# Second buffers for weight tiles and group inputs, and stores moved between DMA queues, in a transformer block on eight cores

## The chip, the cores and the metric

The kernel runs on the 8 cores of one Trainium2 chip, with the same program on each. The metric is the device time of the slowest core, in microseconds (us). Engines are named as in the profile: PE (matmul), DVE (vector), ACT (scalar), POOL (GpSimd), SP (sync, which only issues transfers here).

## The reference

The input is x of shape (4, 4096, 1024). Only what the kernel must compute is shown:

```python
def _weight_quant(w):                       # to -1, 0, 1 times a scale
    scale = 1.0 / jnp.clip(jnp.mean(jnp.abs(w)), 1e-05)
    return jnp.clip(jnp.round(w * scale), -1.0, 1.0) / scale
def _act_quant(x):                          # per row, 8 bits
    scale = 127.0 / jnp.clip(jnp.max(jnp.abs(x), axis=-1, keepdims=True), 1e-05)
    return jnp.clip(jnp.round(x * scale), -128.0, 127.0) / scale
def _bitlinear(x, w):
    return jnp.einsum('bsi,oi->bso', _act_quant(x), _weight_quant(w))
# attention: 16 heads of 64, q and k rotated by position, causal softmax, output projection
x = x + _layernorm(attention(_layernorm(x), wqkv, wo))
h = _layernorm(x)
gate = jax.nn.silu(_bitlinear(h, w_gate)); up = _bitlinear(h, w_up)   # 1024 -> 4096
x = x + _layernorm(_bitlinear(gate * up, w_down))                     # 4096 -> 1024
```

## The kernel before

Two cores share a batch element. Each computes K and V for all 4096 positions and the rest for its own 2048 rows, in tiles of 128 rows; four tiles are a group, or slot, of 512 rows. Every core also quantizes all three FFN weights for itself.

A helper class (Prog) keeps one list of instructions for each engine and writes the waits by hand. Each engine runs its list in order, so a wait holds all that stands behind it in that list. `emit` puts the waits (line 57 is the wait instruction), then a drain on DVE, POOL and ACT (line 65 and line 81 are drains), then the instruction. A drain also stands ahead of a DMA that POOL issues; SP has none. A DMA signals on a lane of a group of semaphores (LANES), taken in turn, and waits for the lane's transfer before. Unless told otherwise, DMAs of SP use sL (4 lanes), those of POOL sGD (2 lanes); stores use sO (2 lanes). "POOLq", "SPq" and the like in the profile are an engine's queue: its waits, drains and DMA issues.

The stages in order of time:

- **Tables and weight loads.** POOL loads wkv and wqq, casting to bf16, in 16 DMAs.
- **K/V stage.** A loop over 32 tiles of x (kb). A round: SP loads xin (two halves, used in turn); layer norm (`ln_chain`: DVE sum at L183, ACT Square at L186, small DVE steps, ACT Sqrt, DVE scaling at L208); 8 PE transposes; 32 matmuls; rotation on DVE; a copy of V into vc and vstg; 8 PE transposes; copies into kTc and kstg (L521). kTc and vc stay in SBUF for the first half of the heads; kstg and vstg are stored by SP to DRAM for the second half. Then each round appends seven steps of the weight loop, 193 in all, so rounds 0 to 27 have some.
  - *Measuring* (w1_step, 96 times): POOL loads a 128x1024 float32 tile into wst; ACT takes Abs with a sum (L398); POOL adds the sum into acc3 (L402).
  - Then once the thresholds (w_thr_step).
  - *Checking* (w2_step, 96 times): POOL loads the tile again into wst; two DVE instructions (L436, L441) compare it with the thresholds and write -1, 0 or 1 as bf16 into qb; POOL stores qb. wst and qb are single buffers.
- **Q stage.** The same for the 16 tiles of xq, without weight work.
- **Attention, heads 0 to 7.** Four slots with 8, 16, 24 and 32 key blocks. `attn_slot` loads a mask (SP, maskb, a single buffer, free after the last mask product at L680), then for four pairs of heads: QK matmuls into lp, Exp on ACT (L666), a mask product on DVE in the last 8 blocks, PV matmuls into cp, a reciprocal on DVE (L696), and ctxT. SP stores ctxT to DRAM (ctxA) after each slot.
- **Reload of K/V, attention, heads 8 to 15.** After each slot SP loads ctxA back and for each of four tiles PE does the output projection into cp; DVE and ACT do a layer norm, add xin (x1t), a second layer norm, and the row quantization (`act_quant_chain`, with a cast on POOL). SP stores x1t and the quantized row (xqq). SP's queue has the xin loads and these stores in the order of the tiles, and the next slot's mask load behind them.
- **Gate/up stage.** SP loads wgT and wuT by transposing DMAs, then for each group xqT (8 transposing DMAs, single buffer). For each tile DVE writes two scales, sgu (L884, L888); for 8 blocks of 512 columns PE does 16 matmuls, ACT the silu (L916), DVE the product into hbuf (L921). Then the row maximum (L929), and for each quarter `act_quant_chain` and a copy of qb into hqb (L948). After the fourth copy lp is free, and SP stores hqb.
- **Down stage.** SP loads wdT (32 transposing DMAs), then for each group hqT (32 transposing DMAs) and x1g (4 loads), both single buffers; for each tile PE does 64 matmuls, then layer norm, the sum (L1022) and the store by SP.

What sets the order around the change is thus the text's own order in each queue, and the waits given by hand.

Of the kernel before, what the change touches and what calls it, by code (L numbers as in the profile page):

```python
# [22 lines left out]
RC = 256.0  # L23
# [87 lines left out]
def build_nc():  # L111
# [115 lines left out]
    def act_quant_chain(src_ap, n, s_ap, dep_v):  # L227
# [12 lines left out]
        v3 = P.emit("vector", lambda e: e.tensor_scalar(  # L240
            qb_[:, 0:n], qt_[:, 0:n], RC, None, ALU.subtract), inc="sV")
# [45 lines left out]
    wst = sbA1("wst", [128, 1024], F32)  # L287
    cosk = sbA1("cosk", [128, NKB * 32], BF16)
# [84 lines left out]
    for c in range(8):  # L373
# [13 lines left out]
    wstate = {"abs": [0, 0], "ga": g_ones, "vq": [0, 0], "store": None,  # L387
              "thrb": 0, "i": 0}
    wsteps = []

    def w1_step(wh, wi, ai, fj):
        pa = 0
        wstate["i"] += 1
        wre = wh.ap().rearrange("(a p) f -> p a f", p=128)
        ld = P.dma("gpsimd", wst[:],
                   wre[:, ai, fj * 1024:(fj + 1) * 1024],
                   dep=[("sS", wstate["abs"][pa])])
        wstate["abs"][pa] = P.emit("scalar", lambda e, pa=pa: e.activation(  # L398
            sq[:], wst[:], AF.Abs,
            accum_out=stats[:, 8:9]),  # L400
            dep=[ld, ("sG", wstate["ga"])], inc="sS")
# [25 lines left out]
    def w2_step(wh, wq_out, wi, ai, fj):  # L427
        pa = 0
        wstate["i"] += 1
        wre = wh.ap().rearrange("(a p) f -> p a f", p=128)  # L430
        wqre = wq_out.ap().rearrange("(a p) f -> p a f", p=128)
        ld = P.dma("gpsimd", wst[:],
# [3 lines left out]
        P.emit("vector", lambda e, wi=wi, pa=pa: e.tensor_scalar(  # L436
            qd_[:, 0:1024], wst[:],
            nthr3[:, wi:wi + 1], None, ALU.is_le),
            dep=[ld, ("sV", wstate["thrb"]), wstate["store"]])
        wstate["vq"][pa] = P.emit("vector", lambda e, wi=wi, pa=pa:  # L440
                                  e.scalar_tensor_tensor(  # L441
                                      qb_[:, 0:1024],
                                      wst[:],
                                      thr3[:, wi:wi + 1], qd_[:, 0:1024],
                                      ALU.is_ge, ALU.subtract), inc="sV")
        wstate["store"] = P.dma("gpsimd",
                                wqre[:, ai, fj * 1024:(fj + 1) * 1024],
                                qb_[:, 0:1024], dep=[("sV", wstate["vq"][pa])],
                                sem="sGD")
# [28 lines left out]
    for kb in range(NKB):  # L478
# [15 lines left out]
        for ni in range(4):  # L494
            for c in range(8):
# [40 lines left out]
    p1_done_o = P.fence("sO")  # L536
# [51 lines left out]
    if PHASE_LIMIT <= 4:  # L588
# [17 lines left out]
                   + P.fence("sO") + P.fence("sL"))  # L606
# [151 lines left out]
    for s_ in range(4):  # L758
# [14 lines left out]
        for tq in range(4):  # L773
# [24 lines left out]
            if PHASE_LIMIT == 522:  # L798
# [37 lines left out]
    p2_done = P.fence("sO")  # L836
# [32 lines left out]
    hq_store = {}  # L869
    lpB_free = [("sS", 0)]  # L870
    silu_guard = {0: 0, 1: 0}
    for g in range(4):
        xl_toks = []
        for c in range(8):
            xl_toks.append(P.dmat("sync", xqT[:, c * 512:(c + 1) * 512],
                                  xqq_h.ap()[g * 512:(g + 1) * 512,
                                             c * 128:(c + 1) * 128],
                                  dep=wl_done
                                  if (g == 0 and c == 0) else []))
        xl_done = [(ln, max(t for l2, t in xl_toks if l2 == ln))  # L880
                   for ln in {ln for ln, _ in xl_toks}]
        for tl in range(4):
            ti = g * 4 + tl
            P.emit("vector", lambda e, ti=ti: e.tensor_tensor(  # L884
# [6 lines left out]
            h_written = {}  # L891
            for nci in range(8):
# [4 lines left out]
                for c in range(8):  # L897
                    matmul(lp[:, pa * 512:(pa + 1) * 512],
                           xqT[:, c * 512 + tl * 128:c * 512 + tl * 128 + 128],
# [5 lines left out]
                for c in range(8):  # L905
                    tgu = matmul(
                        lp[:, 1024 + pa * 512:1024 + (pa + 1) * 512],
                        xqT[:, c * 512 + tl * 128:c * 512 + tl * 128 + 128],
# [5 lines left out]
                if silu_guard[pa]:  # L914
# [5 lines left out]
                vh = P.emit("vector", lambda e, nci=nci, pa=pa:  # L920
                            e.scalar_tensor_tensor(  # L921
                                hbuf[:, nci * 512:(nci + 1) * 512],
# [6 lines left out]
            P.emit("vector", lambda e: e.reduce_max(  # L929
                stats[:, 9:10], hbuf[:], axis=AX, apply_absolute_value=True),  # L930
# [189 lines left out]
```

How the kernel before makes its waits and increments, by code:

```python
    def _w(self, eng, dep):  # L46
        for d in dep:
            if not d:
                continue
            sn, val = d
            if val <= 0:
                continue
            if self.waited[eng].get(sn, 0) >= val:
                continue
            self.waited[eng][sn] = val
            h = self.sem[sn][0]
            self.q[eng].append(lambda e, h=h, v=val: e.wait_ge(h, v))
            self.lastdrain[eng] = False
# [52 lines left out]
def build_nc():  # L111
# [468 lines left out]
                            out_ap=bass.AP(qT[s_], tq * 128,  # L580
                                           [[8 * 512, 128], [512, 8],
                                            [1, 128]]),
                            in_ap=bass.AP(tp, 0,
                                          [[1024, 128], [128, 8], [1, 128]]))
            tp_free_v = vq
    qT_done = P.val("sV")
    esA2.close()
    if PHASE_LIMIT <= 4:
        P._w("sync", P.fence("sO") + P.fence("sL") + P.fence("sGD"))
        P.emit("sync", lambda e: e.wait_ge(P.sem["sV"][0], P.val("sV")))
        return _finish(nc, P, es)
    esAtt = ExitStack()
    sbT = lambda name, shape, dt: esAtt.enter_context(
# [141 lines left out]
                           sem="sO")  # L735
        att["evac_extra"] = [ctxA_store]
    if PHASE_LIMIT <= 5:
        P._w("sync", P.fence("sO") + P.fence("sL") + P.fence("sGD"))
        P.emit("sync", lambda e: e.wait_ge(P.sem["sV"][0], P.val("sV")))
        P.emit("sync", lambda e: e.wait_ge(P.sem["sS"][0], P.val("sS")))
        P.emit("sync", lambda e: e.wait_ge(P.sem["sT"][0], P.val("sT")))
```

## Time and profile before

| | us |
|---|---|
| time, median of 3 runs (lowest, highest) | 6117.34 (6113.45, 6139.25) |
| profiled execution: its own time | 6114.71 |
| profiled execution: span of the slowest core (of all 8) | 6113.2 (6088.8 to 6113.2) |
| busy in the span: PE, PEld | 2253.9, 792.5 |
| busy in the span: DVE, ACT, POOL | 1985.2, 1140.5, 290.2 |
| HBM read, written | 178.40 MB, 73.47 MB |
| mean granted clock of the slowest core | 0.664 of full speed |

The stages begin at about these times of the span: weight loads 202, K/V 285, Q 2196, attention 2491, reload 3255, second attention 3282, gate/up weights 4428, gate/up tiles 4531, down weights 5569, down tiles 5673.

Busy times are sums over the span of one core. The time that an engine sits idle before an instruction stands in square brackets behind it, with what ended the idle stretch. PE's granted clock is given as a share of full speed: 1.00 is 2.4 GHz, 0.50 is 1.2 GHz.

### The profile page before, as it was taken

Reading aid. Unit: us, or ns where it says so; the run is one execution under the profiler, and the core shown is the slowest. Engines: PE = TensorE matmul, PEld = TensorE weight load, DVE = VectorE, ACT = ScalarE, POOL = GpSimd, SP = SyncE. Lnnn points to the kernel's source line nnn. Section 1 sums busy time; section 2 is a strip of 40 time slices with the busy share of each in tenths; the row PEclk is TensorE's granted clock in tenths of the full one; section 3 lists DMA queues with packets and bytes.
Section 4 is the critical chain, followed back from the end, with each engine's and each line's share of the span. In section 5 each row is a group of like instructions: output and inputs, shape, how many; then the busy total and the mean of one; then the engine's idle time right before and its main releaser. Section 6 shows DMA issues by size and latency. Waiting matters only on the chain.

```text
span 6113.2 us, 32252 instructions; the slowest of 8 cores (6088.8 to 6113.2 us)
## 1 busy us (share of the span) xinstructions
PE 2253.9 (37%) x8326; PEld 792.5 (13%) x8326; DVE 1985.2 (32%) x2908; ACT 1140.5 (19%) x1362; POOL 290.2 (5%) x557
## 2 busy tenths in 40 slices
PE   0022221111011234455664555556515434431455
PEld 0011110000000111111110111111102112210122
DVE  4222222322222344433223534342414443451122
ACT  1022110000000000245662152536200000000000
POOL 0111110000000000000000000000000000000000
PEclk9955555555555566667775575757567767766777
DMA  0333332222222110100002101010150000004222
GB/s 4 57 98 98 100 95 74 76 74 70 83 68 71 53 36 31 21 11 11 11 0 66 39 6 45 0 45 0 47 109 21 21 18 24 21 14 91 74 62 62
DMA packets 258582, 291.74 MB, mean 48 GB/s; under 512 B 196192, under 2 KB 204384, under 8 KB 254560
## 3 DMA queue, kind: packets, MB, share of 16 engines
q1 hardware_dynamic: 219488, 155.44, 9.2%
q0 software_dynamic: 38912, 134.24, 7.4%
q8 instruction: 70, 1.15, 0.1%
q14 instruction: 112, 0.92, 0.1%
HBM read 178.40 MB, written 73.47 MB: 41 GB/s over the span
## 4 chain that ended last, share of the span: by engine, by line
DVE 25%; PE 25%; DMA 15%; ACT 10%; issue 8%; SPq 5%; POOLq 4%; DVEq 3%; POOL 3%; ACTq 2%
PE lp L170 18%; ACT pt L666 8%; SPq L107 5%; POOLq L65 4%; DMA wst<-wd 4%; PE cp L170 4%; DMA wst<-wu 4%; DMA wst<-wg 4%; DVE den L696 3%; PE db L170 2%; DVEq L65 2%; DVE qb L441 2%; DVE qd L235 2%; DVE qt L237 2%; ACT sq L398 2%
## 5 line engine op out<-in xcount | busy, mean ns | idle before, releaser
L666 ACT ACTIVATE pt<-lp,cset 128x1024 bf16<-128x1024 f32 x640 | 770.5, 1204 | 681.8 <-PE lp L170 648.4
L216 PE MATMUL tp<-idn,xn 128*128 128x128 bf16 x384 | 48.6, 306 | 1714.1 <-DVE xn L208 1430.9
L170 PE MATMUL cp<-pt,vc 128*65 128x512 bf16 x1280 | 466.5, 452 | 347.0 <-DVE pt L680 164.1
L170 PE MATMUL lp<-wgT,xqT 128*128 128x512 bf16 x1024 | 266.0, 407 | 660.3 <-DVE sgu L888 660.3
L680 DVE TENSOR_TENSOR pt<-pt,maskb 128x1024 bf16<-128x1024 bf16 x256 | 177.1, 692 | 896.4 <-ACT pt L666 896.4
L170 PE MATMUL lp<-wdT,hqT 128*128 128x512 bf16 x1024 | 233.5, 391 | 337.1 <-DMA x1g<-x 318.8
L170 PE MATMUL lp<-qT,kTc 64*128 64x512 bf16 x1280 | 295.2, 468 | 159.6 <-DMA maskb<-masks 159.6
L170 PE MATMUL lp<-wkv,xnT 128*128 128x512 bf16 x1024 | 295.1, 460 | 31.6 <-DVE xnT L221 31.6
L436 DVE TENSOR_SCALAR qd<-wst,nthr 128x1024 f32<-128x1024 f32 x96 | 72.3, 753 | 657.9 <-DMA wst<-wd 234.4
L216 PEld LDWEIGHTS tp<-idn,xn 128*128 128x128 bf16 x384 | 37.2, 138 | 1724.8 <-issue 1724.8
L916 ACT ACTIVATE sq<-lp,sgu 128x512 f32<-128x512 f32 x128 | 87.9, 687 | 908.4 <-PE lp L170 908.3
L170 PE MATMUL cp<-woS,ctxT 64*128 64x512 bf16 x512 | 220.9, 628 | 82.6 <-DVE lns L178 49.9
L170 PE MATMUL lp<-wuT,xqT 128*128 128x512 bf16 x1024 | 246.8, 385 | 0.0
L205 ACT ACTIVATE stats<-stats 128x1 f32<-128x1 f32 x96 | 19.5, 203 | 1150.4 <-DVE stats L202 1150.3
L921 DVE SCALAR_TENSOR_TENSOR hbuf<-lp,sgu,sq 128x512 f32<-128x512 f32 x128 | 96.1, 751 | 408.2 <-ACT sq L916 408.2
L170 PE MATMUL db<-den,onesf 1*128 1x512 f32 x128 | 130.6, 1121 | 252.5 <-DVE den L696 219.6
L231 POOL CAST qi<-qt 128x1024 int32<-128x1024 f32 x80 | 83.2, 1040 | 2931.2 <-DVE qt L228 2931.2
L696 DVE RECIPROCAL den<-cp 1x1024 f32<-1x1024 f32 x32 | 209.8, 6555 | 34.2 <-PE cp L170 34.2
L170 PEld LDWEIGHTS lp<-wgT,xqT 128*128 128x128 bf16 x1024 | 104.3, 103 | 800.3 <-issue 694.8
L398 ACT ACTIVATE sq<-wst 128x1024 f32<-128x1024 f32 x96 | 101.4, 1056 | 557.8 <-DMA wst<-wg 236.1
L186 ACT ACTIVATE sq<-lns 128x1024 f32<-128x1024 f32 x32 | 33.8, 1057 | 802.4 <-DVE lns L178 802.4
L170 PEld LDWEIGHTS cp<-pt,vc 128*65 128x65 bf16 x1280 | 99.2, 119 | 594.5 <-issue 594.5
(132 smaller groups left out, 2470.7 us busy)
## 6 DMA issues: line engine op xcount, KB each, us to landing
wst<-wg POOLq DMA_DIRECT2D x64, 512.0 KB, 3.8
wst<-wu POOLq DMA_DIRECT2D x64, 512.0 KB, 3.8
wst<-wd POOLq DMA_DIRECT2D x64, 512.0 KB, 4.2
xin<-xkv SPq DMA_DIRECT2D x32, 512.0 KB, 4.0
xin<-xq SPq DMA_DIRECT2D x32, 512.0 KB, 3.6
hqs<-hqb SPq DMA_DIRECT2D x16, 1024.0 KB, 4.5
wgq<-qb POOLq DMA_DIRECT2D x32, 256.0 KB, 2.3
wuq<-qb POOLq DMA_DIRECT2D x32, 256.0 KB, 2.3
```

Source lines behind the costliest of these rows:

```text
L65: self.q[eng].append(lambda e: e.drain())
L107: return self._dma(eng, lambda e: e.dma_start_transpose(dst, src), dep, group=sem)
L170: lambda e: e.matmul(out, lhsT, rhs, start=start, stop=stop),
L235: P.emit("vector", lambda e: e.tensor_sub(qd_[:, 0:n], qt_[:, 0:n], qi_[:, 0:n]), dep=[("sG", g1)])
L237: P.emit("vector", lambda e: e.scalar_tensor_tensor(qt_[:, 0:n], qd_[:, 0:n], 0.5, qi_[:, 0:n], ALU.is_ge, ALU.add))
L398: wstate["abs"][pa] = P.emit("scalar", lambda e, pa=pa: e.activation(sq[:], wst[:], AF.Abs, accum_out=stats[:, 8:9]), dep=[ld, ("sG", wsta ...
L441: e.scalar_tensor_tensor(qb_[:, 0:1024], wst[:], thr3[:, wi:wi + 1], qd_[:, 0:1024], ALU.is_ge, ALU.subtract), inc="sV")
L666: sexp = P.emit("scalar", lambda e, pa=pa: e.activation(pt[:, pa * 1024:(pa + 1) * 1024], lp[:, pa * 1024:(pa + 1) * 1024], AF.Exp, bias=c ...
L680: e.tensor_tensor(o, o, m, ALU.mult),
L696: vden = P.emit("vector", lambda e: e.reciprocal(den[64:65, 0:1024], cp[64:65, 0:1024]), dep=[("sT", tdone)], inc="sV")
L916: ss = P.emit("scalar", lambda e, pa=pa: e.activation(sq[:, pa * 512:(pa + 1) * 512], lp[:, pa * 512:(pa + 1) * 512], AF.Silu, scale=sgu[: ...
L921: e.scalar_tensor_tensor(hbuf[:, nci * 512:(nci + 1) * 512], lp[:, 1024 + pa * 512:1024 + (pa + 1) * 512], sgu[:, 1:2], sq[:, pa * 512:(pa ...
```

## The change

1. **Weight loop.** A second input buffer (lns, free in this stage), a second place for the sum (stats column 13), a second intermediate (qt) and a second bf16 output (wqb2), used in turn. The Abs waits for the add of two steps before. The checking stores move from POOL to SP. sGD has 4 lanes.
2. **K/V stores** (kstg, vstg) and the **ctxA stores** move from SP to POOL, on lanes of their own (sGO).
3. **x1, xqq, hqs and out stores** move from SP to ACT (sSC, 4 lanes).
4. **Gate/up.** xqT and hbuf are doubled. The copy of qb into hqb goes; quarters are quantized into qb and hqb1 in turn and each is stored by itself. lp is free for the next tile after the last two products into hbuf. Each group's xqT load waits for the matmuls of two groups before.
5. **Down.** hqT and x1g are doubled, with the same kind of waits.

```diff
-    LANES = {"sL": 4, "sO": 2, "sGD": 2}
+    LANES = {"sL": 4, "sO": 2, "sGD": 4, "sGO": 2, "sSC": 4}
...
     def w1_step(wh, wi, ai, fj):
-        pa = 0
+        pa = wstate["i"] % 2
         wstate["i"] += 1
+        buf = wst if pa == 0 else lns
+        slot = 8 if pa == 0 else 13
         wre = wh.ap().rearrange("(a p) f -> p a f", p=128)
-        ld = P.dma("gpsimd", wst[:],
+        ld = P.dma("gpsimd", buf[:],
                    wre[:, ai, fj * 1024:(fj + 1) * 1024],
                    dep=[("sS", wstate["abs"][pa])])
...
+                accum_out=stats[:, slot:slot + 1]),
+            dep=[ld, ("sG", wstate["gah"][pa])], inc="sS")
+        wstate["gah"][pa] = wstate["ga"] = P.emit(
+            "gpsimd", lambda e, wi=wi, slot=slot: e.tensor_tensor(
+                acc3[:, wi:wi + 1], acc3[:, wi:wi + 1],
+                stats[:, slot:slot + 1], ALU.add),
+            dep=[("sS", wstate["abs"][pa]), ("sG", wstate["ga"])],
             inc="sG")
...
     def w2_step(wh, wq_out, wi, ai, fj):
-        pa = 0
+        pa = wstate["i"] % 2
         wstate["i"] += 1
+        buf = wst if pa == 0 else lns
+        mid = qd_ if pa == 0 else qt_
+        ob = qb_ if pa == 0 else wqb2
...
+        P.emit("vector", lambda e, wi=wi, buf=buf, mid=mid: e.tensor_scalar(
+            mid[:, 0:1024], buf[:],
             nthr3[:, wi:wi + 1], None, ALU.is_le),
-            dep=[ld, ("sV", wstate["thrb"]), wstate["store"]])
+            dep=[ld, ("sV", wstate["thrb"])])
...
+            dep=[wstate["store"][pa]], inc="sV")
+        wstate["store"][pa] = P.dma("sync",
+                                    wqre[:, ai, fj * 1024:(fj + 1) * 1024],
+                                    ob[:, 0:1024],
+                                    dep=[("sV", wstate["vq"][pa])],
+                                    sem="sO")
...
-        st_k_hist[kb] = P.dma("sync", kt2_h.ap()[:, kb * 512:(kb + 1) * 512],
+        st_k_hist[kb] = P.dma("gpsimd",
+                              kt2_h.ap()[:, kb * 512:(kb + 1) * 512],
                               kstg[:],
-                              dep=[("sV", v_k2)], sem="sO")
+                              dep=[("sV", v_k2)], sem="sGO")
...
-        ctxA_store = P.dma("sync", ctxA_h.ap()[:, s_ * 4096:(s_ + 1) * 4096],
+        ctxA_store = P.dma("gpsimd",
+                           ctxA_h.ap()[:, s_ * 4096:(s_ + 1) * 4096],
                            ctxT[0:64, 0:4096], dep=[("sV", P.val("sV"))],
-                           sem="sO")
+                           sem="sGO")
...
-            st_x1_prev = P.dma("sync",
+            st_x1_prev = P.dma("scalar",
                                x1_h.ap()[ti * 128:(ti + 1) * 128, :],
-                               x1t[:], dep=[("sV", v_x1)], sem="sO")
+                               x1t[:], dep=[("sV", v_x1)], sem="sSC")
...
-            st_xq_prev = P.dma("sync",
+            st_xq_prev = P.dma("scalar",
                                xqq_h.ap()[ti * 128:(ti + 1) * 128, :],
-                               qb_[:, 0:1024], dep=[("sV", vq)], sem="sO")
+                               qb_[:, 0:1024], dep=[("sV", vq)], sem="sSC")
...
-    xqT = sbB("xqT", [128, 8 * 512], BF16)
-    hbuf = sbB("hbuf", [128, 4096], F32)
-    hqb = sbB("hqb", [128, 4096], BF16)
+    xqT = sbB("xqT", [128, 2 * 8 * 512], BF16)
+    hbuf = sbB("hbuf", [128, 2 * 4096], F32)
+    hqb1 = sbB("hqb1", [128, 1024], BF16)
...
             for qh in range(4):
-                vq = act_quant_chain(hbuf[:, qh * 1024:(qh + 1) * 1024],
+                ob = qb_ if qh % 2 == 0 else hqb1
+                st_prev = (hq_st_hist.get((ti, qh - 2))
+                           if qh >= 2 else hq_st_hist.get((ti - 1, qh + 2)))
+                vq = act_quant_chain(hbuf[:, hb + qh * 1024:
+                                          hb + (qh + 1) * 1024],
                                      1024, stats[:, 12:13],
-                                     dep_v=[("sV", lastq),
-                                            hq_store.get(ti - 1)])
-                lastq = P.emit("vector", lambda e, qh=qh: e.tensor_copy(
-                    hqb[:, qh * 1024:(qh + 1) * 1024], qb_[:, 0:1024]),
-                    dep=[("sV", vq)], inc="sV")
-            lpB_free = [("sV", lastq)]
-            hq_store[ti] = P.dma("sync", hq_h.ap()[ti * 128:(ti + 1) * 128, :],
-                                 hqb[:], dep=[("sV", lastq)], sem="sO")
+                                     dep_v=[("sV", lastq), st_prev],
+                                     ob=ob)
+                hq_st_hist[(ti, qh)] = P.dma(
+                    "scalar",
+                    hq_h.ap()[ti * 128:(ti + 1) * 128,
+                              qh * 1024:(qh + 1) * 1024],
+                    ob[:, 0:1024], dep=[("sV", vq)], sem="sSC")
+                lastq = vq
+            lpB_free = [("sV", h_written[6]), ("sV", h_written[7])]
+        xq_free[g] = ("sT", tgu)
...
-    hqT = sbC("hqT", [128, 32 * 512], BF16)
-    x1g = sbC("x1g", [128, 4 * 1024], F32)
+    hqT = sbC("hqT", [128, 2 * 32 * 512], BF16)
+    x1g = sbC("x1g", [128, 2 * 4 * 1024], F32)
...
+        if g == 0:
+            hl_dep0 = wdl_done
+        elif g >= 2:
+            hl_dep0 = [hq_free[g - 2]]
+        else:
+            hl_dep0 = []
...
-            out_store[ti] = P.dma("sync",
+            out_store[ti] = P.dma("scalar",
                                   out_h.ap()[ti * 128:(ti + 1) * 128, :],
                                   outb[:, po * 1024:(po + 1) * 1024],
-                                  dep=[("sV", vfin)], sem="sO")
+                                  dep=[("sV", vfin)], sem="sSC")
```

The instructions that write sgu stay where they are: ahead of a tile's matmuls and behind the quantization of the tile before, in DVE's list. The K/V stores stay where they are in the text, ahead of the round's seven weight steps, and so do the xin loads, at the head of a round.

## Rows read from the trace of the kernel before

**Rows 1.** Windows, gate/up: us; busy us (instructions) by engine; clock, DMA share, GB/s.
```profile
4531.00:5565.00 1034.00, 473.27 (x2048) 206.32 (x2048) 455.80 (x542) 89.22 (x129) 66.58 (x64) 0.73 0.05 19
```
**Rows 2.** Chain in order of time, weight loads: start us, us, what.
```profile
212.61 4.87 POOLq L65
```
**Rows 3.** DMA issues: out<-in, queue, kind, count, KB each, median us to landing.
```profile
wuq<-qb POOLq DMA_DIRECT2D x32, 256.0 KB, 2.3
x<-x1t SPq DMA_DIRECT2D x16, 512.0 KB, 2.6
wkv<-wqkv POOLq DMA_DIRECT2D x8, 512.0 KB, 5.4
```
**Rows 4.** Timeline of POOL, measuring: start us, us, what, [idle before, its ender].
```profile
285.37 0.53 POOL L103 DMA_DIRECT2D wst<-wg  x1 [0.73 <-issue]
...
903.39 0.18 POOL L402 TENSOR_TENSOR acc<-acc,stats 128x1 f32<-128x1 f32 x1 [5.76 <-ACT sq L398]
904.14 0.57 POOL L103 DMA_DIRECT2D wst<-wd  x1 [0.57 <-issue]
```
**Rows 5.** Timeline of all engines, one checking step.
```profile
1374.74 0.54 POOL L103 DMA_DIRECT2D wst<-wu  x1 [2.32 <-issue]
1378.67 0.75 DVE L436 TENSOR_SCALAR qd<-wst,nthr 128x1024 f32<-128x1024 f32 x1 [7.58 <-DMA wst<-wu]
1379.50 1.28 DVE L441 SCALAR_TENSOR_TENSOR qb<-wst,thr,qd 128x1024 bf16<-128x1024 f32 x1
1381.57 0.54 POOL L103 DMA_DIRECT2D wuq<-qb  x1 [6.29 <-DVE qb L441]
1384.43 0.54 POOL L103 DMA_DIRECT2D wst<-wu  x1 [2.32 <-issue]
```
**Rows 6.** Chain in order of time: matmuls of K/V tiles 14 and 27, a load.
```profile
922.81 8.66 PE lp L170 x32
...
1824.15 5.09 DMA wst<-wd
...
2036.71 9.77 PE lp L170 x32
```
**Rows 7.** Timeline, a K/V tile beside the measuring pass: its Square and kstg copy.
```profile
733.94 1.06 ACT L186 ACTIVATE sq<-xin 128x1024 f32<-128x1024 f32 x1
...
756.37 0.42 DVE L521 COPY kstg<-tp 128x512 bf16<-128x512 bf16 x1
```
**Rows 8.** Timeline of DVE, a K/V tile without weight work.
```profile
2117.62 1.22 DVE L183 TENSOR_REDUCE stats<-xin 128x1 f32<-128x1024 f32 x1 [5.88 <-DMA xin<-xkv]
...
2139.34 0.42 DVE L521 COPY kstg<-tp 128x512 bf16<-128x512 bf16 x1
```
**Rows 9.** Timeline of PE, turn from the first to the second slot.
```profile
2631.74 1.03 PE L170 MATMUL lp<-qT,kTc 64*128 64x512 bf16 x4 [9.96 <-DMA maskb<-masks]
```
**Rows 10.** Timeline, turn of a slot in the second half.
```profile
3511.68 0.69 DVE L240 TENSOR_SCALAR qb<-qt 128x1024 bf16<-128x1024 f32 x1
3512.51 0.34 SPq L103 DMA_DIRECT2D xqq<-qb  x1
...
3519.16 1.28 ACT L666 ACT_TABLE_LOAD   x1 [15.71 <-PE lp L170]
```
**Rows 11.** Timeline of DVE, gate/up: a quarter's copy, and a turn of groups.
```profile
4759.42 0.43 DVE L948 COPY hqb<-qb 128x1024 bf16<-128x1024 bf16 x1 [0.15 <-DVE qb L240]
...
4792.10 0.16 DVE L884 TENSOR_TENSOR sgu<-sxinv,wmean 128x1 f32<-128x1 f32 x1 [13.27 <-DMA xqT<-xqq]
```
**Rows 12.** Timeline, down stage, a turn of groups.
```profile
5743.03 41.72 SPq L107 DMA_TRANSPOSE hqT<-hqs  x32
...
5794.87 5.62 PE L170 MATMUL lp<-wdT,hqT 128*128 128x512 bf16 x13 [59.05 <-DMA x1g<-x]
```
**Rows 13.** Windows, down stage: a later tile and the first of a group.
```profile
5690.00:5706.00 16.00, 13.97 (x64) 6.20 (x64) 5.78 (x10) 2.63 (x4) 0.00 (x0) 1.00 0.09 34
...
5794.00:5812.00 18.00, 16.62 (x64) 6.80 (x64) 0.35 (x1) 0.00 (x0) 0.00 (x0) 0.83 0.00 0
```

More of the change, by code:

```diff
@@ L867, in build_nc @@
                for ln in {ln for ln, _ in wl_toks}]
-    hq_store = {}
+    hq_st_hist = {}
     lpB_free = [("sS", 0)]
     silu_guard = {0: 0, 1: 0}
+    h_written = {}
+    xq_free = {}
     for g in range(4):
+        xo = (g % 2) * 4096
+        if g == 0:
+            xl_dep0 = wl_done
+        elif g >= 2:
+            xl_dep0 = [xq_free[g - 2]]
+        else:
+            xl_dep0 = []
         xl_toks = []
         for c in range(8):
-            xl_toks.append(P.dmat("sync", xqT[:, c * 512:(c + 1) * 512],
+            xl_toks.append(P.dmat("sync",
+                                  xqT[:, xo + c * 512:xo + (c + 1) * 512],
                                   xqq_h.ap()[g * 512:(g + 1) * 512,
                                              c * 128:(c + 1) * 128],
-                                  dep=wl_done
-                                  if (g == 0 and c == 0) else []))
+                                  dep=xl_dep0 if c == 0 else []))
         xl_done = [(ln, max(t for l2, t in xl_toks if l2 == ln))
@@ L898, in build_nc @@
                     matmul(lp[:, pa * 512:(pa + 1) * 512],
-                           xqT[:, c * 512 + tl * 128:c * 512 + tl * 128 + 128],
+                           xqT[:, xo + c * 512 + tl * 128:
+                               xo + c * 512 + tl * 128 + 128],
                            wgT[:, c * 4096 + nci * 512:
@@ L907, in build_nc @@
                         lp[:, 1024 + pa * 512:1024 + (pa + 1) * 512],
-                        xqT[:, c * 512 + tl * 128:c * 512 + tl * 128 + 128],
+                        xqT[:, xo + c * 512 + tl * 128:
+                            xo + c * 512 + tl * 128 + 128],
                         wuT[:, c * 4096 + nci * 512:
@@ L928, in build_nc @@
                 silu_guard[pa] = vh
-            P.emit("vector", lambda e: e.reduce_max(
-                stats[:, 9:10], hbuf[:], axis=AX, apply_absolute_value=True),
+            P.emit("vector", lambda e, hb=hb: e.reduce_max(
+                stats[:, 9:10], hbuf[:, hb:hb + 4096], axis=AX,
+                apply_absolute_value=True),
                 dep=[("sV", h_written[7])])
@@ L983, in build_nc @@
     lpC_free = [("sV", 0)]
+    hq_free = {}
+    xg_free = {}
     for g in range(4):
+        ho = (g % 2) * 16384
+        xgo = (g % 2) * 4096
+        if g == 0:
+            hl_dep0 = wdl_done
+        elif g >= 2:
+            hl_dep0 = [hq_free[g - 2]]
+        else:
+            hl_dep0 = []
         hl_toks = []
         for ic in range(32):
-            hl_toks.append(P.dmat("sync", hqT[:, ic * 512:(ic + 1) * 512],
+            hl_toks.append(P.dmat("sync",
+                                  hqT[:, ho + ic * 512:ho + (ic + 1) * 512],
                                   hq_h.ap()[g * 512:(g + 1) * 512,
                                             ic * 128:(ic + 1) * 128],
-                                  dep=wdl_done
-                                  if (g == 0 and ic == 0) else []))
+                                  dep=hl_dep0 if ic == 0 else []))
         hl_done = [(ln, max(t for l2, t in hl_toks if l2 == ln))
                    for ln in {ln for ln, _ in hl_toks}]
+        if g >= 2:
+            xg_dep0 = hl_done + [xg_free[g - 2]]
+        else:
+            xg_dep0 = hl_done
         xg_toks = []
@@ L996, in build_nc @@
             xg_toks.append(P.dma(
[L997 removed]
+                "sync", x1g[:, xgo + a_ * 1024:xgo + (a_ + 1) * 1024],
                 x1_h.ap()[g * 512 + a_ * 128:g * 512 + (a_ + 1) * 128, :],
[L999 removed]
+                dep=xg_dep0 if a_ == 0 else []))
         xg = [(ln, max(t for l2, t in xg_toks if l2 == ln))
@@ L1010, in build_nc @@
                         lp[:, ni * 512:(ni + 1) * 512],
-                        hqT[:, ic * 512 + tl * 128:
-                            ic * 512 + tl * 128 + 128],
+                        hqT[:, ho + ic * 512 + tl * 128:
+                            ho + ic * 512 + tl * 128 + 128],
                         wdT[:, ic * 1024 + ni * 512:
```

79 lines of the change are left out of this document (38 added, 41 removed).

## The prediction

> **What bounds the kernel now.** I read the windows by stage first, then the chain of work that ended last, then timelines around each place that the diff touches, then the queues' own waits. No engine is busy for even 40% of the span, so each stage is bound by waits between engines. In the gate/up stage PE is busy for 473 us and DVE for 456 us of 1034 [rows 1], and the two hardly overlap. In the K/V stage the weight loop on GpSimd's queue sets the pace: one load, one use, one hand-back at a time [rows 4 to 6]. In the down stage whole groups of tiles wait for loads [rows 12].
>
> One row decides much of what follows. GpSimd's queue drains before each instruction. After a load of wkv the chain shows 4.87 us in line 65, the drain, behind an issue of 0.53 us; together that is 5.40 us [rows 2], exactly the 5.4 us from that load's issue to its landing [rows 3]. The second load is on another lane, so no semaphore holds it. For the store of wuq the same holds: 2.3 us to landing [rows 3], and the next load is issued 2.86 us after it [rows 5]. So I take it that two transfers issued from GpSimd never overlap here: each costs its landing plus 0.5 us.
>
> **The change part by part.**
>
> *Measuring pass (96 loads, Abs, sum).* Two buffers are to let a load run beside an Abs. But the queue of GpSimd is load, add, load, add, and the add waits for the Abs of its own load. The next load stands behind that add in the same queue, so nothing overlaps: 0 saved. From 285.37 to 904.14 there are 95 steps of 6.51 us [rows 4], and these stay. What comes in is worse. The stores of kstg and vstg move onto GpSimd's queue, ahead of the round's seven loads, and the first waits for DVE's last copy of the K/V tile. Until now that tile's chain ran beside the loads. It can't start earlier either: its Square stands behind the seven Abs of the round before on ACT. From that Square to the end of the kstg copy are 22.9 us [rows 7]. Then come the two stores: 0.8 us from a DVE end to the issue on GpSimd, and 2.86 us from a store's issue to the next transfer for 256 KB [rows 5]; for half the bytes I take 2.7, so 6.2 us in all. A round now lasts 7 x 6.51 = 45.6 us. It becomes 6.2 + 44.4 (seven steps without the 1.2 from the last Abs to a next load) + 22.9 = 73.5, or 27.9 more. Twelve rounds give +335. The first round's loads start at 306.9 instead of 285.4, +22. The mixed round (5 loads, thresholds, one checking step) gets the same addition and a late input load, less what its shorter run of loads hid: +31. Sum +388 us.
>
> The Trainium skill's main page (Best Practices) says to double-buffer for performance, so that transfers overlap compute. The rows show why it would not pay here: the second buffer is there, the queue order is not. By that rule the pass would shrink; this is a rival below.
>
> *Checking pass (96 loads, two DVE instructions, store).* The stores go to SP and the loads stay on GpSimd with nothing between them, so here the second buffer does work. A step today takes 9.69 us [rows 5]: load 3.9, DVE 2.1, hand-over 0.8, store and its drain 2.9. New: one load per landing plus 0.5. I take 4.0 for wg and wu (3.9 now, and stores beside them) and 4.7 for wd (5.1 in the chain [rows 6], 3.9 for the others), so 4.5 and 5.2 us. The DVE pair, 2.1 us, fits beneath. But SP's queue gets the seven stores ahead of the next tile's input load, so that load is issued only after the last store and is no longer hidden: 0.6 us to its issue and 4.9 until DVE starts on it. A round is then 6.2 (both K/V stores) + 6 x 4.5 + 4.0 + 2.3 + 5.5 + 22.2 (input landed to kstg copied, [rows 8]) = 67.2 for wg and wu, and 72.1 for wd. The 13 rounds from 922.81 to 2036.71 take 85.7 each [rows 6]. Nine of the one and four of the other are 893 us against 1114: -221 us. The last round with four steps gives -2. The rounds without weight work lose the wait for the input load, since SP's queue no longer holds stores: 5.88 us idle becomes nearly 0 [rows 8], three times: -17.
>
> K/V stage together: 388 - 221 - 19 = +148 us.
>
> *Attention.* The ctxA store leaves SP's queue, so the next mask load is no longer behind it. It can go after the last mask product, 15 us earlier. PE idles 9.96 us for that mask [rows 9]; only the evacuation of cp, which lets the first product with V start, stays in the way, so 9.7 us are saved at three turns: -29. The store before the reload of K/V gains GpSimd's hand-over: +1. In the second half the mask load comes before the tile's stores and lands under the output projection. Exp then waits only for the xqq store, now on ACT's own queue: DVE ends at 3512.37 [rows 10], then 0.15 + 0.4 of issue and the table load of 1.28 us, so Exp starts at 3514.2 instead of 3520.46: 6.3 us at three turns, -19. The x1 store stands before the Square of x1 on ACT. No transfer from ACT is in this trace. From below it costs nothing (ACT had about 0.2 us of slack there). An SP issue takes 0.34 us [rows 10], and I take 0.3 on the path, 16 times: +5. From above, if ACT's drain held until landing as GpSimd's does, 2.6 us [rows 3] 16 times, and some 11 for xqq: +53.
>
> *Gate/up.* hbuf is doubled and lp is freed by the last products, so that PE could start the next tile beside the quantization. But its first matmul also waits for sgu, which DVE writes in its queue after the whole quantization of the tile before. Nothing overlaps: 0. What is left is the copy into hqb: 0.43 us and 0.15 of wait before it, 64 times [rows 11], with the gap after it 0.62: -40. The stores of a quarter land in about 2.3 us [rows 3] beneath the next quarter's 5.5. The xqT loads are prefetched: DVE idles 13.27 us for them [rows 11] at three group turns: -40. The last store is smaller: -2.
>
> *Down.* hqT and x1g are doubled. SP can issue the next group's 32 transposes (41.7 us, [rows 12]) and x1g (about 8 us) during the 62 us in which PE works on a group. PE idles 59.05 us at a turn [rows 12], there are three, and 1.5 of each is the ordinary gap between tiles: -174. After such an idle stretch the first tile has a granted clock of 0.83 over its window, that is part of it at 1.2 instead of 2.4 GHz, and takes 16.6 us instead of 14.0 [rows 13]; without it, -8.
>
> **Sum.** 148 - 29 + 1 - 14 - 40 - 40 - 2 - 174 - 8 = -158 us. The profiled execution took 6114.7 us (span 6113.2), 0.04% under the median of the runs, 6117.3. Forecast: 6114.7 - 158 = 5957 us.
>
> **The rivals.**
>
> *GpSimd's drain does not hold until landing.* Then checking loads go in pairs, 3.5 us a step (land 3.9, hand-over 0.8, DVE 2.1, halved), and the K/V stores cost 3 us less each round: 95 + 86 us less, 5776. Against it: two transfers of different length with the same equality [rows 2, 3, 5]. Chance 0.1.
>
> *Measuring pass overlaps, as the second buffer would have it.* Then the +388 us would not come and the rest would stay: 5569. The queue's order speaks against it. Chance 0.03.
>
> *ACT's drain holds.* +53: 6010. Chance 0.1.
>
> *The other side: GpSimd can't feed the loads while DVE works.* Now, each checking load is issued when DVE is idle [rows 5]; in the new kernel each is issued 0.3 us after DVE starts on the buffer before. If writing the descriptors had to wait for both DVE instructions, a load would take up to 2 us more; from 1.7 us more per load over 95 loads the gain is gone, and at 2 the time is 5957 + 190 = 6147, slower. For it: nothing in this trace has them together. Against: Abs loads issued while DVE worked on the K/V tile kept their 6.5 us step [rows 4]. Chance 0.07.
> The Trainium skill's page "SBUF — State Buffer" (its note on DVE blocking a GpSimd-issued DMA) says that DVE in a two-port mode, as an fp32 copy is, keeps GpSimd from writing descriptors. By that rule the first instruction, not both, would add up to 0.75 us to a load, an estimate of 71 us: 6028. No run here shows it yet.
>
> *The down-stage prefetch is not hidden,* because transposes beside ordinary loads get slower than 62 us a group: up to 174 back, 6131. They take 42 now with nothing beside them. Chance 0.03.
>
> **How the numbers follow.** The forecast has 0.67 (5900 to 6010, by load landings of 0.3 us either way, 30 us, and K/V stores of 0.5 us either way, 27). The cases above hold the rest. The range must take in ACT's drain and a partial form of both GpSimd rivals: 5850 to 6040. A measurement of this kernel tells 0.5%, 31 us, from no change. Faster than that are all but the two last rivals: 0.9; within it 0.05; slower 0.05.
>
> **What would show it.** POOL's loads in the measuring pass with a pause of some 29 us before each seven; MM rounds 73 us apart before the thresholds and 67 to 72 after; DVE waiting for xin in each checking round; checking loads 4.5 us apart and never two in flight; PE idle some 30 us between gate/up tiles, 2.5 less than before; PE without idle turns in the down stage. Wrong would be: loads closer than their landing, PE working under the quantization, ACT idle for 2.6 us after a store.

## The result and the profile after

The changed kernel takes 5926.7 us (median of 8 runs, 5914.95 to 5948.52), the kernel before 6115.4 beside it (8 runs): a ratio of 0.969, with a 95% interval of 0.967 to 0.971. The profiled execution took 5932.3 us with a span of 5930.7, against 6114.7, so 182.4 us less; the forecast was 158 less. The stages, by the start of one instruction each, before and after:

| stage | its mark | before | after | change | forecast |
|---|---|---|---|---|---|
| measuring pass | kstg copy of tile 14 | 938.3 | 1308.5 | +370 | +388 |
| checking pass | kstg copy of tile 27 | 2053.3 | 2175.7 | -248 | -221 |
| rest of K/V | last kstg copy | 2194.7 | 2298.3 | -19 | -19 |
| attention, heads 0 to 7 | issue of the reload of V | 3255.5 | 3336.8 | -22 | -28 |
| attention, heads 8 to 15 | first transpose for the gate/up stage | 4424.3 | 4496.0 | -10 | -14 |
| gate/up, with the first loads of the down stage | first x1g load | 5664.9 | 5664.5 | -72 | -82 |
| down | last block of matmuls | 6089.5 | 5906.8 | -182 | -182 |

Each change is the shift at that mark less the shift at the mark before; of the +370, 4 are there at tile 0 already (300.3 and 304.6). The table compares the slowest core of each trace, 6 before and 7 after. With each core set against itself, the medians over the eight cores are +371, -245, -18, -31, -14, -70 and -178. The marks of after, from the timeline of DVE (start us, us, engine, line, operation): the copies into kstg of tiles 0, 14, 27 and 31.

```profile
304.56 0.42 DVE L535 COPY kstg<-tp 128x512 bf16<-128x512 bf16 x1
...
1308.51 0.42 DVE L535 COPY kstg<-tp 128x512 bf16<-128x512 bf16 x1
...
2175.67 0.43 DVE L535 COPY kstg<-tp 128x512 bf16<-128x512 bf16 x1
...
2298.32 0.42 DVE L535 COPY kstg<-tp 128x512 bf16<-128x512 bf16 x1
```

The first transpose for the gate/up stage is SP's first into wgT, at 4424.28 before and 4495.98 after; the 4428 that stands above for the stage before is the next one, into wuT.

So the change lengthens the K/V stage by 104 us and wins it back, with 182 us more, in the four stages behind it. The measuring pass, the timeline of POOL (in brackets the idle time before it and what ended it):

```profile
875.64 0.58 POOL L103 DMA_DIRECT2D kt<-kstg  x1 [23.07 <-DVE kstg L535]
878.23 0.54 POOL L103 DMA_DIRECT2D v<-vstg  x1 [2.01 <-issue]
880.89 0.54 POOL L103 DMA_DIRECT2D wst<-wu  x1 [2.12 <-issue]
886.24 0.18 POOL L409 TENSOR_TENSOR acc<-acc,stats 128x1 f32<-128x1 f32 x1 [4.81 <-ACT sq L404]
887.02 0.57 POOL L103 DMA_DIRECT2D lns<-wu  x1 [0.60 <-issue]
892.52 0.18 POOL L409 TENSOR_TENSOR acc<-acc,stats 128x1 f32<-128x1 f32 x1 [4.93 <-ACT sq L404]
```

What stood in [rows 4] as load, add, load, add without end is now interrupted: POOL waits 23.07 us for DVE's copy into kstg, then issues two stores, and 5.25 us after the first of them the first load. Between loads there is still the add, which waits for Abs. From 880.89 to 887.02 are 6.13 us for a step although the loads alternate between two buffers. A round takes 70.3 to 73.8 us.

The checking pass, POOL again, with the loads one landing apart:

```profile
1572.90 0.55 POOL L103 DMA_DIRECT2D kt<-kstg  x1 [32.72 <-DVE kstg L535]
1575.47 0.55 POOL L103 DMA_DIRECT2D v<-vstg  x1 [2.02 <-issue]
1578.13 0.54 POOL L103 DMA_DIRECT2D lns<-wg  x1 [2.11 <-issue]
1582.60 0.54 POOL L103 DMA_DIRECT2D wst<-wg  x1 [3.94 <-issue]
1586.87 0.53 POOL L103 DMA_DIRECT2D lns<-wg  x1 [3.73 <-issue]
```

The step of 9.69 us of [rows 5] is down to 4.27 to 4.57 in this round: no store and no DVE pair stands in the queue. The end of the same round, in the chain of work that ended last (start us, us, what): SP's last store, then the next tile's input load.

```profile
1609.40 1.30 DVE wqb L453
1610.78 0.04 issue
1610.81 0.33 SPq L103
...
1611.24 3.95 DMA xin<-xkv
```

DVE waits 4.65 us for that input here, and 4.1 to 5.1 us in each such round. POOL's 32.72 us of idle time ahead of a round are the landing of the last load, its DVE pair, this wait and the tile's chain.

Gate/up: the turn between tiles on DVE and PE. Compare the quarter's end of [rows 11]: the copy is gone.

```profile
4719.86 0.69 DVE L242 TENSOR_SCALAR hqb<-qt 128x1024 bf16<-128x1024 f32 x1
4720.64 0.16 DVE L911 TENSOR_TENSOR sgu<-sxinv,wmean 128x1 f32<-128x1 f32 x1
4720.88 0.16 DVE L915 TENSOR_TENSOR sgu<-sxinv,wmean 128x1 f32<-128x1 f32 x1
4721.18 3.32 PE L170 MATMUL lp<-wgT,xqT 128*128 128x512 bf16 x8 [30.32 <-DVE sgu L915]
```

PE waits for sgu L915 as before, though hbuf has a second half and lp was free from the last products on. In the down stage the turn of groups is gone. PE's timeline: the four tiles of a group and the head of the next.

```profile
5672.53 15.88 PE L170 MATMUL lp<-wdT,hqT 128*128 128x512 bf16 x64 [135.01 <-DMA x1g<-x]
5689.94 13.97 PE L170 MATMUL lp<-wdT,hqT 128*128 128x512 bf16 x64 [1.53 <-DVE lns L178]
...
5720.92 13.97 PE L170 MATMUL lp<-wdT,hqT 128*128 128x512 bf16 x64 [1.52 <-DVE lns L178]
5736.41 3.83 PE L170 MATMUL lp<-wdT,hqT 128*128 128x512 bf16 x17 [1.52 <-DVE lns L178]
```

The last of these lines stands where [rows 12] have 59.05 us of idle time: 1.52 us now, and the granted clock across it, from 5736 to 5752, is 1.00, so the slow first tile of [rows 13] went with the idle time.

### The profile page after: what moved, and what is told of

It is laid out like the page before. It is cut to its first block, busy times and chain, and to the rows that moved or that the text cites. A ratio compares the mean times of both kernels' runs of the same rounds, so it can differ in the third digit from the quotient of the medians.

```text
span 5930.7 us, 32405 instructions; the slowest of 8 cores (5882.1 to 5930.7 us)
## 1 busy us (share of the span) xinstructions
PE 2271.9 (38%) x8326; PEld 793.0 (13%) x8326; DVE 1958.4 (33%) x2844; ACT 1142.2 (19%) x1362; POOL 274.9 (5%) x529
## 4 chain that ended last, share of the span: by engine, by line
PE 28%; DVE 25%; DMA 13%; ACT 11%; issue 8%; POOLq 5%; DVEq 3%; SPq 3%; POOL 2%; ACTq 2%
PE lp L170 20%; ACT pt L682 8%; POOLq L65 4%; PE cp L170 4%; DVE den L712 4%; SPq L107 3%; DVEq L65 3%; PE db L170 2%; DMA lns<-wd 2%; DMA lns<-wu 2%; DMA wst<-wd 2%; DMA lns<-wg 2%; DVE qd L237 2%; DVE qt L239 2%; ACT sq L404 2%
## 5 line engine op out<-in xcount | busy, mean ns | idle before, releaser
L170 PE MATMUL cp<-pt,vc 128*65 128x512 bf16 x1280 | 479.3, 463 | 410.4 <-ACT pt L682 189.5
L170 PE MATMUL lp<-wdT,hqT 128*128 128x512 bf16 x1024 | 225.5, 381 | 157.8 <-DMA x1g<-x 135.0
L170 PE MATMUL lp<-wuT,xqT 128*128 128x512 bf16 x1024 | 253.4, 392 | 0.0
L192 DVE TENSOR_SCALAR stats<-stats 128x1 f32<-128x1 f32 x96 | 14.7, 153 | 651.7 <-ACT sq L186 646.6
L186 ACT ACTIVATE sq<-xin 128x1024 f32<-128x1024 f32 x48 | 50.7, 1057 | 921.7 <-DMA xin<-xkv 895.2
L404 ACT ACTIVATE sq<-wst 128x1024 f32<-128x1024 f32 x48 | 50.7, 1057 | 499.3 <-DMA wst<-wg 233.1
```

The lines of the kernel that those rows point to most:

```text
L170: lambda e: e.matmul(out, lhsT, rhs, start=start, stop=stop),
L404: "scalar", lambda e, buf=buf, slot=slot: e.activation(sq[:], buf[:], AF.Abs, accum_out=stats[:, slot:slot + 1]),
```

## The experiments

Each is the changed kernel with one thing altered, unless it says otherwise, and a single run, save the last. The kernel before took 6098.3 us (one run) beside the first four and 6099.0 (median of six, 6090.4 to 6106.1) beside the others. With the ratio of 0.969 the changed kernel would take about 5908 there. That is an estimate, since it was not run beside them, and the differences below are from it. Less than about 16 us, the spread of those six runs, means nothing.

### Both K/V stores back on SP

```diff
-        st_k_hist[kb] = P.dma("gpsimd",
+        st_k_hist[kb] = P.dma("sync",
                               kt2_h.ap()[:, kb * 512:(kb + 1) * 512],
                               kstg[:],
-                              dep=[("sV", v_k2)], sem="sGO")
+                              dep=[("sV", v_k2)], sem="sO")
```

The store of vstg and the fence behind the stage are changed in the same way.

> The changed kernel with one edit undone: the stores of kstg and vstg are back on SP. My theory: the measuring pass lost its overlap because those stores stand ahead of the loads in GpSimd's queue and wait for the K/V tile. Then measuring rounds go from 71.5 back to about 45.6 us, and checking rounds fall from 65 to about 55, since the first two loads of a round are already in; about 5932 - 365 - 137 + 15 = 5445 us. Rival, that the loads and the K/V tile slow each other in some other way (a shared transfer path): rounds stay near 71 us and the time within 30 us of 5932.

Measured: 5418.0 us, 490 less. Measuring rounds took 42.5 to 48.8 us, the checking rounds 54.2 to 56.5 (wg, wu) and 58.6 to 60.6 (wd), and the last kstg copy starts at 1798.8 in place of 2298.3. So two stores of 2 us each cost 26 us a measuring round and 10 a checking round by what is queued behind them: in this run the loads go on while the tile's chain works. These stores alone cost over twice what the whole change gains.

### No drain ahead of a DMA on GpSimd

```diff
-        if eng in self.AUTODRAIN and not self.lastdrain[eng]:
+        if (eng in self.AUTODRAIN and not self.lastdrain[eng]
+                and not (eng == "gpsimd" and (inc or "")[:3] in ("sGD", "sGO"))):
```

> The changed kernel, with the drain left out ahead of each transfer that GpSimd issues (semaphore waits stay). Theory: the drain holds until the transfer before has landed. Without it, the two K/V stores and the first load go about 1 us apart instead of 2.6, and checking loads go in pairs at about 3.5 us a step instead of 4.4: 27 rounds x 4 us and 13 rounds x 5.4 us less, about 5754 us. Rival, that GpSimd itself is busy until a transfer has landed, drain or not: spacing and time stay, 5932.

Measured: 5693.6 us, 214 less. The timeline of POOL at the head of a checking round:

```profile
1426.13 0.55 POOL L104 DMA_DIRECT2D kt<-kstg  x1 [33.55 <-DVE kstg L536]
1426.67 0.55 POOL L104 DMA_DIRECT2D v<-vstg  x1
1427.21 0.54 POOL L104 DMA_DIRECT2D lns<-wg  x1
1427.74 0.54 POOL L104 DMA_DIRECT2D wst<-wg  x1
1434.39 0.53 POOL L104 DMA_DIRECT2D lns<-wg  x1 [6.12 <-DVE wqb L454]
1436.60 0.53 POOL L104 DMA_DIRECT2D wst<-wu  x1 [1.68 <-DVE qb L454]
```

Four transfers start within 1.6 us, 0.54 apart, where the same four take 9.7 us from the first to the last issue with the drain (1572.90 to 1582.60). So it is the drain that holds POOL until its transfer has landed, not the DMA issue. Measuring rounds were 65 to 68 us, checking rounds 57 to 65. The expectation was 60 us too high. Some 24 us of that are the starting point: it went from 5932, and the changed kernel would have taken about 5908 beside this run. The other 36 lie where I had not looked: in the weight loads at the start, 16 transfers on four lanes now with several in flight, though each took longer (the median of wkv from 5.3 us to 8.7). The first kstg copy starts at 262.3 in place of 304.6, 42 us earlier.

### No add between the measuring loads

```diff
-        wstate["gah"][pa] = wstate["ga"] = P.emit(
-            "gpsimd", lambda e, wi=wi, slot=slot: e.tensor_tensor(
-                acc3[:, wi:wi + 1], acc3[:, wi:wi + 1],
-                stats[:, slot:slot + 1], ALU.add), ...
+                accum_out=acc96[:, slot:slot + 1]),   # one column for each Abs
...
+            va = P.emit("vector", lambda e, wi=wi: e.reduce_sum(
+                acc3[:, wi:wi + 1], acc96[:, wi * 32:(wi + 1) * 32],
+                axis=AX), ...                          # once, before the thresholds
```

> The changed kernel, with the add on GpSimd taken out of the measuring steps: each Abs writes its sum to a column of its own, and DVE sums 96 columns once. Theory: the add, which waits for the Abs of its own load, is what keeps the next load back although there are two buffers. Steps go from 6.5 to about 4.35 us (landing plus 0.5), a round from 71.5 to about 58, about 5760 us. Rival, that a transfer from HBM sets the step and not the order in the queue: steps stay at 6.5, 5932 us.

Measured: 5749.1 us, 159 less. Measuring rounds were 58.0 to 61.7 us instead of some 71.5, and checking rounds stayed at 65 (wg, wu), with 69 to 74 for wd. The timeline of POOL:

```profile
723.21 0.54 POOL L103 DMA_DIRECT2D lns<-wu  x1 [2.07 <-issue]
727.56 0.54 POOL L103 DMA_DIRECT2D wst<-wu  x1 [3.81 <-issue]
732.00 0.53 POOL L103 DMA_DIRECT2D lns<-wu  x1 [3.90 <-issue]
736.27 0.53 POOL L103 DMA_DIRECT2D wst<-wu  x1 [3.75 <-issue]
```

A step is 4.27 to 4.44 us here and 4.45 on average, instead of 6.37: now the second buffer does what it is there for. It was the order of POOL's list that held it, as the prediction had it.

### The down part alone, on the kernel before

Here the kernel before gets only the new down stage: doubled hqT and x1g, loads a group ahead, stores by ACT.

> The kernel before with the down stage of the changed one alone (hqT and x1g doubled, out stores on ACT). Theory: this part is worth its three idle turns and the clock after them, independent of the rest: 6115 - 182 = 5933 us. Rival, that part of the gain in the down stage comes from what the other edits left behind: well above 5933.

Measured: 5920.8 us against 6098.3 for the kernel before beside it, 178 less; by the medians over the eight cores the down stage took 178 less as well. The down part alone is worth nearly all that the whole change is (189 by the medians). The rest cancels within the noise: a loss of 104 us in K/V against gains of 22, 10 and 72.

### The scales sgu ahead of the stage

DVE computes all 32 scales once, ahead of the loop, and the two instructions in each tile go.

```diff
-            P.emit("vector", lambda e, ti=ti: e.tensor_tensor(
-                sgu[:, 0:1], sxinv[:, ti:ti + 1], wmean3[:, 0:1], ALU.mult),
-                dep=xl_done + [("sS", P.val("sS"))])
...
-                    scale=sgu[:, 0:1]), dep=ssdep, inc="sS")
+                    scale=sgu[:, ti:ti + 1]), dep=ssdep, inc="sS")
```

> The changed kernel, with both scales of all 16 gate/up tiles computed once ahead of the stage, so that a tile's matmuls wait for no DVE instruction behind the quantization. Theory: PE can then start two blocks beside the quantization, but block 2 waits for product 0, which stands behind the quantization in DVE's queue; some 8 us a tile and 125 in all, 5807 us. Rival, that sgu alone held the overlap back: tiles of about 34 us instead of 61, 15 x 27 = 400 us less, 5530 us.

Measured: 5820.3 us, 88 less; a tile takes 54.1 to 55.2 us in place of 59.5 to 61.2. The timeline of PE around the quantization of a tile:

```profile
4612.39 1.89 PE L170 MATMUL lp<-wgT,xqT 128*128 128x512 bf16 x8
4614.11 1.89 PE L170 MATMUL lp<-wuT,xqT 128*128 128x512 bf16 x8
4639.32 3.36 PE L170 MATMUL lp<-wgT,xqT 128*128 128x512 bf16 x8 [23.32 <-DVE hbuf L951]
4642.52 1.89 PE L170 MATMUL lp<-wuT,xqT 128*128 128x512 bf16 x8
```

PE runs two blocks of the next tile ahead and then waits 23.32 us for the first product, which stands in DVE's list behind the whole quantization: lp has room for two blocks only. So sgu was the first of two things that kept PE out, and the smaller one.

### And the quantization interleaved

The quantization of a tile is cut into five pieces, which DVE does behind products 0, 2, 3, 5 and 6 of the next tile; its stores stand in ACT's list behind the next silu.

```diff
+                if qpend and nci in QAT:       # QAT = (0, 2, 3, 5, 6)
+                    qpend.pop(0)()
```

> As the run with the scales computed ahead, and the quantization of a tile is put in five pieces between the products of the next tile in DVE's queue; its stores are issued by ACT behind the next silu. Theory: the order of DVE's queue is what is left; a tile then lasts as long as DVE works on it, about 35 us against 61, about 5545 us. Rival, that PE and DVE slow each other or PE is given a lower clock: tiles well above 40 us.

Measured: 5630.1 us, 278 less, and 85 above the expected 5545. A tile takes some 41 to 42.5 us, not 35. The timeline of PE:

```profile
4695.38 3.57 PE L170 MATMUL lp<-wgT,xqT 128*128 128x512 bf16 x8 [5.47 <-DVE hbuf L957]
4698.75 2.00 PE L170 MATMUL lp<-wuT,xqT 128*128 128x512 bf16 x8
...
4708.67 1.89 PE L170 MATMUL lp<-wgT,xqT 128*128 128x512 bf16 x8 [1.02 <-DVE hbuf L957]
...
4722.35 3.11 PE L170 MATMUL lp<-wgT,xqT 128*128 128x512 bf16 x8 [2.77 <-DVE hbuf L957]
```

The wait for DVE is down from 23.32 to 5.47 us, but a product still waits while DVE is in a piece, and DVE in turn stands idle before the first product of the tile, in its own timeline:

```profile
4701.72 0.75 DVE L957 SCALAR_TENSOR_TENSOR hbuf<-lp,sgu,sq 128x512 f32<-128x512 f32 x1 [6.49 <-ACT sq L950]
```

The 35 us took DVE to be busy all the time; with waits of both engines for each other it isn't.

### K/V stores on SP, and the input load a round ahead

The first experiment, and the load of xin for the next tile moved ahead of this round's weight steps in SP's list.

```diff
+        if kb + 1 < NKB:
+            pn = (kb + 1) % 2
+            xin_ld[kb + 1] = P.dma(
+                "sync", xin[:, pn * 1024:(pn + 1) * 1024], ...
         for _ in range(7):
             if wsteps:
```

> The changed kernel with the K/V stores back on SP and the next K/V tile's input load issued ahead of the round's seven steps in SP's queue. Theory: the checking stores on SP were exposing that load; checking rounds lose a further 5.5 us beyond the run with the K/V stores on SP: about 5445 - 77 = 5370 us. Rival, that the load is late for want of bandwidth: no further gain.

Measured: 5350.1 us, 68 less than the first experiment. Checking rounds are 50.4 to 54.6 us in place of 54.2 to 60.6, the measuring rounds stay at 44.0 to 49.2. The weight stores ahead of the input load thus cost 4.3 us a checking round on average (55 us over the 13), and DVE's wait for xin in these rounds, 5.1 to 7.2 us in the first experiment, is gone.

### All of them together

Stores on SP, input ahead, no drain, no add, sgu ahead and interleaved.

> All of it: K/V stores on SP, input load ahead, no add between loads, no drain ahead of GpSimd's transfers, scales ahead, quantization interleaved. If the gains are of separate waits they add up, as far as one does not cover another: 5370 - 385 (gate/up) - 170 (measuring steps) and 100 or so from the drain, about 4710 us. If DVE or the loads become the bound of the K/V stage earlier, 4800 to 4900.

Measured: 4763.2 us (median of 4 runs, 4756.6 to 4767.9), a ratio of 0.781 to the kernel before (0.779 to 0.782). It lies between the two forecasts, 4710 and 4800 to 4900. Measuring rounds are 28 to 32 us, checking rounds 48 to 51, the last kstg copy starts at 1428.2. The sum of the separate gains would be 558 (stores and input) + 214 + 159 + 278 = 1209 us, and 1145 came, so they overlap in part; which pair does, no run separates. The timeline of POOL in a checking round:

```profile
691.39 0.53 POOL L104 DMA_DIRECT2D lns<-wg  x1 [4.55 <-DVE wqb L455]
694.48 0.53 POOL L104 DMA_DIRECT2D wst<-wg  x1 [2.56 <-DVE qb L455]
699.03 0.53 POOL L104 DMA_DIRECT2D lns<-wg  x1 [4.03 <-DVE wqb L455]
```

The loads now wait for DVE to free a buffer, so what sets the checking pass is DVE's list, in which the weight instructions and the tile's chain take turns.

## Why the prediction was right, point by point

**Measuring pass, +388: right in mechanism, 18 us too high.** The loads didn't overlap (6.37 us a step on average, with two buffers), the stores held the seven loads of each round, and both causes were shown singly: without the add 4.45 us a step, without the two stores in this queue 42.5 to 48.8 us a round. The term that was mis-sized is the round, 73.5 us forecast and 71.7 measured on average. Half of it is the step between two loads, six a round: 6.37 on average, where the sum had 6.51. The rest is the tile's chain from its Square to the end of the kstg copy, 22.3 on average for 22.9, and the way from there to the first load, 5.94 for 6.2. The first load came 4 us later than forecast, at 310.9, which took some of it back.
By the double-buffering rule of the Trainium skill (the main page, "Trainium Kernel Development and Optimization", Best Practices) the pass would have shrunk. The trace of after disagrees, and that of the run without the add agrees: the second buffer paid only once nothing in the queue waited for the work on the first.

**Checking pass, -221: right in mechanism, 27 us too cautious.** A round was 64.5 to 65.5 us (the first of these 67.8) and 68.5 to 71.3, against 67.2 and 72.1. The largest term that was mis-sized is the wait for the input load: 4.65 us in the round shown, where the sum had 5.5. The others are smaller: the step, 4.40 in that round for 4.5; the tile's chain, 21.9 for 22.2; the two stores, 5.97 for 6.2. The landings were 3.7 to 3.9 us by the medians of this pass, 4.1 for wd, where the sum had 4.0 and 4.7. The lost cover of the input load came as forecast, and the run that restored the cover got it back.

**The rest of K/V, -19: right.** Rounds without weight work went from 28 to 22 to 23 us.

**Attention, -28 and -14: right.** By the two traced cores the gains are 22 and 10, by the medians over the eight cores 31 and 14. The groups of lines on PE in the first half, after:

```profile
L170 PE MATMUL cp<-pt,vc 128*65 128x512 bf16 x640 | 240.4, 464 | 169.5 <-DVE pt L696 78.1 <-ACT pt L682 56.4 <-DVE ctxT L733 34.9
L170 PE MATMUL lp<-qT,kTc 64*128 64x512 bf16 x640 | 150.4, 476 | 6.8 <-DMA maskb<-masks 6.8
```

The idle time for masks was 36.2 us before and is 6.8: three turns of some 10 us, as forecast (that of [rows 9] is one). The same 640 products with V took 232.9 us before and 240.4 now, and those with K went from 147.9 to 150.4, so by this pair of cores ten us went back. But that is a difference between cores and no effect of the change: over the eight cores the products with V took 220.8 to 232.9 us before (median 226.9) and 222.2 to 240.4 after (median 225.5). In the second half the table load is where the sum put it, 0.2 us behind the xqq store. The timeline of ACT:

```profile
3595.43 0.34 ACTq L103 DMA_DIRECT2D xqq<-qb  x1
3595.95 1.28 ACT L682 ACT_TABLE_LOAD   x1 [9.62 <-DVE qb L242]
```

**Gate/up, -82: right in mechanism, 10 us too high.** The group turns gave 41 us (40 forecast): on average 75.9 us from one sgu to the next at a turn before, 62.1 elsewhere. The copy was worth less than 0.62 us a quarter: a quarter took 6.17 us and takes 5.67, since a gap of 0.23 stays in its place, so the 64 quarters give 32 us and not 40. Another 3.5 us came in the weight loads ahead of the first tile, which the sum did not have. And PE took part of it back: its products with wuT went from 246.8 to 253.4 us in this stage and those with wgT from 265.6 to 267.3. For wuT this holds on all eight cores: 245.2 to 248.6 us before, 250.8 to 253.4 after. The windows of after show where, the first 7 us behind a wait and 10 us further on (us; busy us of PE, PEld, DVE, ACT, POOL; clock, DMA share, GB/s):

```profile
4841.10:4848.10 7.00, 6.91 (x19) 2.54 (x20) 0.00 (x0) 0.32 (x1) 0.00 (x0) 0.58 0.11 40
4850.00:4860.00 10.00, 10.00 (x48) 4.50 (x46) 2.25 (x3) 2.06 (x3) 0.00 (x0) 1.00 0.00 0
```

The granted clock is 0.58 over those 7 us, so most of them are at 1.2 GHz, and 0.78 over the 6.4 us behind such a wait before (from 4592.6 on). Why PE stays slow for longer after a wait that is 2 us shorter, no run here shows.
That sgu and then the quantization in DVE's list keep the second hbuf from paying was shown by two runs, 88 and 278 us.

**Down, -182: right**, by the marks of the traced cores exactly, 178 by the medians over the eight, and 178 in the run by itself. The fear that SP couldn't issue a group's transposes in 62 us did not come true: PE's idle time over the whole stage is on the page of after, and all but 135.0 of its 157.8 us are the 15 gaps of 1.52 us between tiles:

```profile
L170 PE MATMUL lp<-wdT,hqT 128*128 128x512 bf16 x1024 | 225.5, 381 | 157.8 <-DMA x1g<-x 135.0
```

**The rivals.** *GpSimd's drain doesn't hold*: fallen. With it two issues are never closer than a landing, without it they are 0.54 us apart. *The measuring pass overlaps*: fallen, as above. *ACT's drain holds*: fallen. The timeline of ACT in after:

```profile
3545.19 0.35 ACTq L103 DMA_DIRECT2D x<-x1t  x1
3545.74 1.06 ACT L186 ACTIVATE sq<-x1t 128x1024 f32<-128x1024 f32 x1 [3.22 <-DVE x1t L818]
```

The Square starts 0.2 us after the issue of a store that lands 5.2 us after it (median of 16). *GpSimd can't feed loads while DVE works*: fallen. The chain in the checking pass has a load issued with DVE idle, and one that was issued at 1586.87, when 0.33 us of DVE's instruction L447 (1586.45 to 1587.20) were left:

```profile
1578.13 3.88 DMA lns<-wg
...
1586.87 3.99 DMA lns<-wg
```

The two differ by 0.11 us, and the step stayed 4.27 to 4.57. All the loads of the pass say the same: 81 were issued like the second, and by buffer and weight their median landings are 3.71 to 4.13 us, against 3.75 to 4.07 in the measuring pass, where no L447 runs; no pair of these medians is more than 0.1 us apart.
By the note of "SBUF — State Buffer" in the Trainium skill on DVE blocking a DMA issued from GpSimd, the second load could be late by what was left of L447, 0.33 us here, where the prediction took up to 0.75. The trace doesn't bear that out for these loads. It is no test of loads issued at the very start of such an instruction, since none was.
*The down prefetch isn't hidden*: fallen.

So the forecast of 5957 was 25 us above the profiled 5932. K/V came out 18 and 27 us shorter than forecast, and the stages behind it gained 6, 4 and 10 us less. That the total is nearer than its parts is luck: errors of 45 one way and 20 the other.

## What to carry to other kernels

A second buffer pays only if the next load can be issued while the first is in use: before you add one, write down what stands between two loads in the issuing engine's list, and what that waits for. A store that is moved to another queue takes its wait along, and it is the loads behind it that pay; here two stores of 2 us each cost 490 us. Where a drain is put ahead of each DMA of GpSimd, count that queue as one transfer at a time.

## What the runs showed of the hardware that I had not expected

- Without the drain GpSimd issued DMAs 0.54 us apart, and the last of the 16 weight loads landed 41 us earlier (244.8 against 285.7), though they were in flight for 8.7 us by the median and up to 14.0 (those of wkv 5.3 with the drain).
- The x1 store from ACT landed 5.2 us after its issue by the median (5.0 in the run without GpSimd's drains), where the same 512 KB from SP took 2.6 in the kernel before [rows 3]. ACT's queue is not the reason. In the trace of after four of the 16 stores, the last of each slot, have no other transfer beside them and landed in 2.6 to 2.7 us; the other twelve have SP's load of xin in flight and took 3.8 to 6.2. The run without GpSimd's drains shows the same split, 2.6 against 3.8 to 5.9. So what slows the store goes with what is in flight beside it. It cost nothing here, since nothing waits for it closely.
